# Placing tokens into expert slots with one-pass operands and a weight in two parts

## What was changed

The one-hot matrix and the columns become fp32r, so that TensorE takes each product in one pass. A token's weight is split into a part rounded to fp32r and the rest, and `val` has three column blocks in place of two: the token's number, the high part and the low part. The slot table adds the two parts. The zone of the routing tiles grows by 1 KB.

```diff
--- before.py
+++ after.py
@@ -99,7 +99,7 @@
                 assert self.at <= self.end, (name, self.at, self.end)
                 return made
 
-        KEEP, FRONT, ATTN, MLP, ROUTE = 46 * 1024, 36 * 1024, 73 * 1024, SET * 4, 12 * 1024
+        KEEP, FRONT, ATTN, MLP, ROUTE = 46 * 1024, 36 * 1024, 73 * 1024, SET * 4, 13 * 1024
         top = 16512
         keep = Zone(top, top + KEEP)
         top += KEEP
@@ -225,8 +225,10 @@
         jobi = sb("jobi", [1, COLS], I32)
         donef = sb("donef", [1, E])
         donei = sb("donei", [1, E], I32)
-        hot = [sb(f"hot{r}", [P, P]) for r in range(4)]
-        val = [sb(f"val{r}", [P, 2, COLS]) for r in range(4)]
+        hot = [sb(f"hot{r}", [P, P], F32R) for r in range(4)]
+        val = [sb(f"val{r}", [P, 3, COLS], F32R) for r in range(4)]
+        wts_h = sb("wts_h", [P, TOPK, NT], F32R)
+        wts_l = sb("wts_l", [P, TOPK, NT])
         tokf = sb("tokf", [P, 3, COLS])
         toki = sb("toki", [P, COLS], I32)
 
@@ -1080,7 +1082,7 @@
                     last = pe.transpose(bank[6][:, kd * P:(kd + 1) * P], xg[r][:, kd * P:(kd + 1) * P], ident[:, :])
                 last.then_inc(tj_ps, 1)
 
-            slots = bank[7][:, 0:2 * COLS]
+            slots = bank[7][:, 0:3 * COLS]
 
             def place_tokens(H):
 
@@ -1110,7 +1112,7 @@
                     if H == 8:
                         pe.wait_ge(pre_ev, 1)
                         pe.wait_ge(consts, 2)
-                        pe.matmul(slots, ones[:, :], zero[:, :, :].rearrange("p a d -> p (a d)")[:, 0:2 * COLS],
+                        pe.matmul(slots, ones[:, :], zero[:, :, :].rearrange("p a d -> p (a d)")[:, 0:3 * COLS],
                                   start=True, stop=False, skip_group_check=True).then_inc(hot_ps, 1)
                     if H > HOT_H:
                         place_tokens(H)
@@ -1419,6 +1421,8 @@
                 step(ve.tensor_scalar(wexp[:, 2, :], wexp[:, 1, :], 1.0, None, ALU.add))
                 step(ve.reciprocal(wts[:, 0, :], wexp[:, 2, :]))
                 step(ve.tensor_tensor(wts[:, 1, :], wts[:, 0, :], wexp[:, 1, :], ALU.mult))
+                step(ve.tensor_copy(wts_h[:, :, :], wts[:, :, :]))
+                step(ve.tensor_tensor(wts_l[:, :, :], wts[:, :, :], wts_h[:, :, :].bitcast(F32), ALU.subtract))
 
             def route_counts():
 
@@ -1489,7 +1493,7 @@
 
             row_of, col_of = [posf[:, n, :, :].rearrange("p c t -> p (c t)") for n in range(2)]
             tok_of = rowid[:, :, :].rearrange("p c t -> p (c t)")
-            wt_of = wts[:, :, :].rearrange("p c t -> p (c t)")
+            wt_of = [t.rearrange("p c t -> p (c t)") for t in (wts_h[:, :, :].bitcast(F32), wts_l[:, :, :])]
 
             def one_hot(n):
 
@@ -1497,8 +1501,10 @@
                 ve.tensor_scalar(hot[n % 4][:, :], iota[:, :], row_of[:, n:n + 1], None, ALU.is_equal)
                 ve.tensor_scalar(val[n % 4][:, 0, :], iota[:, 0:COLS], col_of[:, n:n + 1], tok_of[:, n:n + 1],
                                  ALU.is_equal, ALU.mult)
-                ve.tensor_scalar(val[n % 4][:, 1, :], iota[:, 0:COLS], col_of[:, n:n + 1], wt_of[:, n:n + 1],
-                                 ALU.is_equal, ALU.mult).then_inc(hot_rdy, 1)
+                for v in range(2):
+                    last = ve.tensor_scalar(val[n % 4][:, 1 + v, :], iota[:, 0:COLS], col_of[:, n:n + 1],
+                                            wt_of[v][:, n:n + 1], ALU.is_equal, ALU.mult)
+                last.then_inc(hot_rdy, 1)
 
             def one_hots(H):
 
@@ -1508,7 +1514,9 @@
             def slot_table():
 
                 ve.wait_ge(hot_ps, at(hot_ps, TOPK * NT + 1))
-                step(ve.tensor_copy(tokf[:, 0:2, :], view(bank[7], 2, COLS)))
+                mark(ve.tensor_copy(tokf[:, 0, :], bank[7][:, 0:COLS]))
+                step(ve.tensor_copy(tokf[:, 1, :], bank[7][:, COLS:2 * COLS]))
+                mark(ve.tensor_tensor(tokf[:, 1, :], tokf[:, 1, :], bank[7][:, 2 * COLS:3 * COLS], ALU.add))
                 step(ve.scalar_tensor_tensor(out=tokf[:, 2, :], in0=tokf[:, 0, :], scalar=0.0, in1=spare[:, :],
                                              op0=ALU.is_equal, op1=ALU.mult))
                 step(ve.tensor_tensor(tokf[:, 2, :], tokf[:, 2, :], tokf[:, 0, :], ALU.add))
```

## What the kernel has to compute

```python
x = x + xattn(layernorm(x), ctx_1024, ctx_1024, ...)
xt = layernorm(x).reshape(-1, 256)                # 2048 tokens
base_y = swiglu_mlp(xt, base_wgu, base_wd, 704)
probs = softmax(xt @ gate_w)                      # 8 experts
topw, topi = top_k(probs, 2)
topw = topw / sum(topw)
cw = zeros((2048, 8)).at[arange(2048)[:, None], topi].add(topw)
out = base_y
for e in range(8):
    out = out + cw[:, e:e + 1] * swiglu_mlp(xt, exp_wgu[e], exp_wd[e], 704)
x = x + out
```

## The kernel as it stood

| | before |
|---|---|
| median of 3 runs | 692.8 us (691.39 to 695.79) |
| profiled execution | 692.42 us, span 689.7 us |
| TensorE matmul busy | 621.9 us (90%) |
| VectorE busy | 376.0 us (55%) |
| ScalarE busy | 318.9 us (46%) |
| GpSimd busy | 253.1 us (37%) |
| the chain that ended last | PE 75%, DVE 8%, DMA 5%, SPq 4%, issue 4%, ACT 2% |

### Its profile

The page is one execution under the profiler, slowest core; times in us unless marked ns, Lnnn a source line. Parts: engine busy times, 40 slices in busy tenths (PEclk is TensorE's granted clock), DMA queues, the critical chain, the costliest instruction groups (busy, mean ns, idle before and its releaser), DMA issues.

```text
span 689.7 us, 14601 instructions
## 1 busy us (share of the span) xinstructions
PE 621.9 (90%) x4061; PEld 578.1 (84%) x4062; DVE 376.0 (55%) x860; ACT 318.9 (46%) x853; POOL 253.1 (37%) x212
## 2 busy tenths in 40 slices
PE   1999679999999844998999999999999999999993
PEld 1888568888888732888999999999999999999992
DVE  4664456787777556388998443333333333333331
ACT  1554668898898322553333333333333333333331
POOL 6465234344432445242322403343333333424321
PEclk9999799999999989999999999999999999999997
DMA  7799998999997797556565326764555583721212
GB/s 235 263 290 283 233 344 259 251 275 241 269 266 226 236 407 264 191 195 227 186 209 165 133 85 234 265 200 144 175 152 151 176 280 62 274 38 30 46 16 23
DMA packets 73827, 137.95 MB, mean 200 GB/s; under 512 B 8673, under 2 KB 44257, under 8 KB 73793
## 3 DMA queue, kind: packets, MB, share of 16 engines
q1 hardware_dynamic: 63520, 125.72, 56.1%
q0 software_dynamic: 7488, 10.23, 8.7%
q10 hardware_dynamic: 2784, 1.59, 0.9%
HBM read 82.46 MB, written 55.05 MB: 199 GB/s over the span
## 4 chain that ended last, share of the span: by engine, by line
PE 75%; DVE 8%; DMA 5%; SPq 4%; issue 4%; ACT 2%; ACTq 1%; POOL 0%; DVEq 0%; POOLq 0%
PE bank L944 11%; PE bank L1031 10%; PE bank L1032 9%; PE bank L1033 9%; PE bank L1059 5%; PE bank L933 5%; PE bank L1062 5%; PE bank L1043 5%; PE bank L1061 4%; PE bank L893 4%; PE bank L924 3%; PE bank L874 2%; DMA xn_tab<-xn 2%; SPq L383 2%; DMA k_st<-qk_tab 1%
## 5 line engine op out<-in xcount | busy, mean ns | idle before, releaser
L553 POOL TENSOR_TENSOR hl<-raw,hl 128x768 fp32r<-128x768 f32 x54 | 98.8, 1830 | 197.1 <-ACT hl L711 146.9
L1526 DVE TENSOR_TENSOR act<-sg,bank 128x384 f32<-128x384 f32 x110 | 57.2, 520 | 172.9 <-PE bank L1033 152.2
L789 ACT ACTIVATE sg<-bank 128x384 f32<-128x384 f32 x110 | 51.1, 464 | 170.7 <-PE bank L1033 170.6
L645 POOL DMA_INDIRECT out<-ye,toki x39 | 61.8, 1585 | 164.2 <-ACT ye L810 120.2
L1059 PE MATMUL bank<-ring,act_h 128*128 (+1 forms) x330 | 102.3, 310 | 5.2 <-DVE y_s L1551 3.9
L1031 PE MATMUL bank<-ring,xjh 128*128 x312 | 104.1, 334 | 3.1 <-issue 3.0
L1033 PE MATMUL bank<-ring,xjh 128*128 x312 | 100.7, 323 | 0.0
L1032 PE MATMUL bank<-ring,xjl 128*128 x312 | 100.7, 323 | 0.0
L944 PE MATMUL bank<-pT,vpad 128*128 128x256 f32 x384 | 91.8, 383 | 0.0
L730 ACT ACTIVATE prob<-bank,nmax 128x256 f32<-128x256 f32 x192 | 88.7, 485 | 6.5 <-DVE nmax L1288 5.2
L1062 PE MATMUL bank<-ring,act_l 128*128 (+1 forms) x330 | 90.6, 282 | 0.0
(11 more groups left out here) (170 smaller groups left out, 1158.6 us busy)
## 6 DMA issues: line engine op xcount, KB each, us to landing
split_tab<-hl SPq DMA_DIRECT2D x36, 704.0 KB, 4.3
ring<-split_tab SPq DMA_DIRECT2D x36, 704.0 KB, 6.8
raw<-L_ffn_exp_wgu SPq DMA_DIRECT2D x32, 352.0 KB, 4.5
split_tab<-hl SPq DMA_DIRECT2D x9, 768.0 KB, 3.9
ring<-split_tab SPq DMA_DIRECT2D x9, 768.0 KB, 10.3
q_st<-qk_tab SPq DMA_DIRECT2D x48, 128.0 KB, 3.8
k_st<-qk_tab SPq DMA_DIRECT2D x96, 64.0 KB, 3.8
ring<-split_tab SPq DMA_DIRECT2D x9, 640.0 KB, 11.3
```

The lines of the kernel that those rows point to most:

```text
L553: pool.tensor_tensor(hl[r][:, 1, :], raw[r][:, :], hl[r][:, 0, :].bitcast(F32), ALU.subtract).then_inc(lo_rdy, 1)
L645: pool.indirect_dma_start(out[:, :], bass.IndirectOffsetOnAxis(toki[:, t:t + 1], 0), ye[t % DEEP][:, :], None, compute_op=ALU.add).then_in ...
```

## Expected

VectorE was to bound the shared MLP's stretch with placements, growing it by at least 3.7 us; 0.5 us idle and 0.4 us small work made about 4.5 us. From 692.8 us it predicted 697.0 us, range 692.0 to 700.0 us.

## Timing with the edit

The kernel now needs 0.69% more time.

The changed kernel took 698.8 us (median of 9 runs, 697.21 to 701.73) beside 693.9 us for the kernel before (9 runs on the same chips): ratio 1.0069, 95% interval 1.005 to 1.0088. It is 4.9 us slower.

A forecast was written before the change was run, and what follows sets the result against it.

The forecast's parts named there:

- VectorE sets the pace: In the shared MLP's half-tiles with placements, VectorE would need 47.1 us where the stretch had 43.4, growing it at least 3.7 us.
- Its reason for discounting TensorE: In the placements' stretch, TensorE's 42.22 busy us of 43.40 hold waits for the last one-hot of a half-tile.
- The price of the third compare: On VectorE, a second 40-column compare-and-weigh for each of 32 placements, 0.21 us each, adds 6.7 us at an unchanged rate.
- TensorE's gain: One-pass products cut a placement from 0.20 to about 0.11 us; 32 give 2.9 us, turned into waiting if VectorE paces.
- The idle time that dependences keep: In the placements' stretch, some 0.5 us of idle time comes on top of the growth of at least 3.7 us.
- The small terms: The longer slot table and the split of the weights add 0.4 us.
- nothing gave the delay back: After the placements' stretch TensorE is full to the end, so nothing later recovers the delay.
- The strongest way to the other side: fp32r outputs might free VectorE from 6.4 us of stalls in the placements' stretch; TensorE's 2.9 us come through, 690 us.

## Afterwards

### Why the prediction was right

**Main cause.** The change adds a third compare for each of 32 groups to VectorE, which then paces the 11 half-tiles that carry the placements. With that compare alone added, unread, and the old two-pass products kept, the kernel took 697.3 us, ratio 1.0063 (1.0037 to 1.0088), against 1.0069 (1.005 to 1.0088) for the whole change. With the one-pass products alone it took 692.4 us, 0.9987 (0.9966 to 1.0007). So the loss, or most of it, is the compare's: the whole change with two-pass products, which has the same compare, took 696.5 us, 1.0036 (1.0015 to 1.0057).

**VectorE sets the pace.** The prediction held that VectorE, with 40.4 of 43.4 us busy, had too little room for the compare and would set the pace, although TensorE showed 42.2. That was right. From the first one-hot to the last product VectorE had 42.95 us of work in 46.1 us before; with the third compare it has 47.7 to 47.8 us and the stretch is 48.6 to 51.4 us, whichever product TensorE makes. Its reason for discounting TensorE, that its busy time holds waits for the last one-hot, was right in part only: before the change the products' weight loads waited 2.6 us for VectorE, of which 0.8 us show as idle time of the matmuls. Both engines were close to full, and it is the compare that makes VectorE the limit.

**The price of the third compare.** Forecast were 32 x 0.21 = 6.7 us; VectorE's busy time rose by 4.9 us. The interval of 0.21 us from one compare to the next holds (349.71 to 349.92 us after). But VectorE was held up less by GpSimd: by an estimate from mean times over undisturbed ones, its compares in the stretch lost 32 x (491 - 292) and 31 x (410 - 273) ns = 10.6 us before, and 32 x ((495 - 296) + (345 - 296) + (309 - 277)) ns = 9.0 us after. GpSimd had seven such instructions in the stretch either way, and more of their time now fell beside VectorE instructions that read PSUM, which are not held.

**TensorE's gain.** Forecast: 0.20 to 0.11 us for a placement, 2.9 us in all, turned into waiting. Three products went from 0.59 to 0.36 us, which is 0.12 us each, and the products' waiting for VectorE from 0.8 to 6.5 us. With one-pass products and no third compare, 3.1 us less work on TensorE shortened the stretch by 1.5 us, and the time was 692.4 us at a ratio whose interval includes 1.

**The idle time that dependences keep.** This term was mis-sized. Forecast were 0.5 us on top of VectorE's work; in the profile VectorE stood idle for 3.6 of 51.45 us, 3.1 us of it in three waits for a result that follows TensorE's products. With two-pass products and the same third compare it stood idle for only 1.3 of 49.0 us. Part of this follows from the faster products themselves: where TensorE waits for a group, its gap is mostly 0.50 us with one-pass products and at most 0.35 us with two-pass ones. Beyond that the prediction left out two things that the profile of the change has and the other has not. A GpSimd instruction held up the last compare that a waiting product needed, and TensorE stood 2.10 us. And TensorE's granted clock in the stretch fell to 0.93: 384-column products then start 0.32 us apart in place of 0.17, and VectorE must wait for them in turn. In this pair of profiles all this goes with 2.8 us (51.4 against 48.6). How much of it the one-pass products cause is not shown: which compare GpSimd meets was seen in one execution of each kernel, and the clock over whole executions averaged 0.966 both with the whole change and with the third compare and the old products. In the times (698.8 against 696.5 us, ratios whose intervals overlap) the size stays open.

**The small terms and the sum.** 0.4 us were forecast for the longer slot table and the split of the weights. From the last product to the first gathered tile the kernels take 19.7 and 19.8 us, so the longer table cost next to nothing; the split lies ahead of the first one-hot, where the profiles scatter by 3 us, and can't be told from that. Behind that tile the kernels take 292.4 and 292.7 us: as forecast, nothing gave the delay back. The parts of the forecast, 3.7, 0.5 and 0.4 us, add up to 4.6 us, and the 697.0 us that it named are 4.2 us above its starting point of 692.8; measured were 4.9 us in the medians and 5.3 us in the stretch. That it came so close is in part luck: 1.8 us too much for the compares and some 3 us too little for the idle time cancelled in part.

**The strongest way to the other side** was that fp32r outputs would free VectorE from its stalls. They don't: an undisturbed compare of 40 columns takes 296 ns with fp32r and 292 with f32, and one beside GpSimd's 1.85 us still takes 1.89 us.

### What to carry to other kernels

A faster product pays only where TensorE sets the pace; look, stretch by stretch, at whether its busy time is followed by waits for the last operand, and count what making the new operand costs its producer. Here 0.08 us less on TensorE for a placement was bought with 0.21 us more on a VectorE that had 3 us to spare in 46. Less work on an engine that another one holds up becomes mostly waiting: with one-pass products and no third compare, TensorE's waits for VectorE's columns rose from 0.8 to 2.9 us, and the time stayed within noise. And a compare that a waiting product needs may be worth keeping clear of GpSimd, which no run tried: one that met a GpSimd instruction made TensorE stand 2.10 us.

### What the runs showed of the hardware

- A compare of VectorE with all its data in SBUF lasted until the GpSimd instruction beside it ended: 1.89 us beside 1.85 us at 357.32 us, 292 to 296 ns alone. A multiplication and a subtraction of VectorE with one operand in PSUM were not held: 0.54 and 0.55 us at 348.16 and 348.62 us in the kernel after, while GpSimd ran from 347.86 to 349.70 us. The Trainium skill, page "SBUF — State Buffer", section "SBUF: two separate sides", has an exclusive lock on a port pair which VectorE and GpSimd share: of a VectorE instruction in a two-port mode and a GpSimd instruction, the one that starts first has the pair for its whole length. The trace agrees that the compare waits for the whole GpSimd instruction (1.89 beside 1.85 us); in which mode the compares ran it doesn't show.
- TensorE's granted clock fell in a stretch where before the change it had been 1.00: to 0.93 with a third compare and one-pass products, and to 0.88 with those products moved behind the down projection. It stayed at 1.00 in the two profiles with the third compare and two-pass products, and in the one with one-pass products alone. The Trainium skill, page "TensorE: Matmul & The Clock Gate", Part 1, says that the slow clock is the default and activity releases it; the rows agree as far as they go, since TensorE had stood waiting ahead of each fall: 0.22, 0.50 and 0.50 us at 335.8 to 337.4 us ahead of a clock of 0.81 in 340 to 345 us, 2.10 us at 360.6 to 362.7 us within a clock of 0.74 in 360 to 365 us, and four times 1.84 to 2.19 us in the kernel with the products moved. Not every wait had a fall behind it: after two of 0.50 us at 347.1 and 348.0 us the clock stayed at 1.00 in 345 to 350 us.
